# A graph-attention layer on one core: a 128-row column-sum operand and a reordered prologue

## The chip, the cores and the metric

The kernel runs on one core of a Trainium2 chip. The metric is the device time of one execution in microseconds (us). A core has TensorE (PE in the profile, its weight loads PEld), VectorE (DVE), ScalarE (ACT), GpSimd (POOL), and SyncE (SP), each with its own instruction stream, joined by semaphores. TensorE writes into PSUM, eight banks of 512 float32 columns; everything else lives in SBUF.

## The reference

```python
h = maximum(_layernorm(x), 0)          # x: 4096 x 128
h = h @ W                              # W: 128 x 128
s1, s2 = h @ a[:128, 0], h @ a[128:, 0]
e = leaky_relu(s1[:, None] + s2[None, :], 0.2)
attention = softmax(where(adj > 0, e, -9e15), axis=1)   # adj: 4096 x 4096 int32, sparse
out = x + elu(attention @ h)
```

The 64 MB adjacency matrix is read once. A row of adjacency without a single edge gets a uniform softmax, so its result is the mean of all rows of h.

## The kernel before

The 4096 nodes are 32 blocks of 128 (`T`). A **prologue** computes, by groups of four blocks (g = 0 to 7): moments of x (DVE L703, L709), the inverse deviation (`deviations`, ACT L519 and L521), normalised x (POOL L323, DVE L727), its transpose (PE `turn`, L369), the rectified transpose (`rectify`, ACT L529), the product with W and a (PE L398) and its evacuation to `hs` (`read_h`, ACT L536 or DVE L833). From `hs` come exponential factors `cqf`/`cqp`, and for each block t a scaled operand `gs[t]` as a float16 high part (`g_high`, ACT L546) and low part (`g_low`, DVE L826). `low` is a minimum over the first `RUN_GROUPS` groups; it is turned on TensorE (L410), and gives `bias_v`, which the factors `vf` need. `c_rows` holds the factors that all later output tiles need; POOL sends them through DRAM into `cp`.

The **main part** has four output tiles of 1024 nodes (s = 0 to 3; s = 1 to 3 are one hardware loop), each over 32 blocks jb. For a block ACT turns 128x1024 adjacency integers, brought by SP through a ring of 16 buffers, into `mask` (`sanitise`, L561), DVE makes the float32 weights `w` (L819) as a maximum and a minimum, and TensorE multiplies the high float16 half of w with both parts of gs (L430, 258 columns) and the low half with the high part (L433, 129 columns), for each of eight 128-node slices, one PSUM bank each (`products`). I call these two matmuls a pair; a block is eight pairs. Blocks go two at a time (`GB`), first four banks and then the other four.

In block 27 (`TINY_BLOCK`) each of the eight banks also gets a matmul of `tiny`, a constant bf16 operand of 64 rows, with `mean_rows` (L432): this adds a negligible multiple of the column sum of h, which decides only where a node has no edge. `mean_rows` is made in the prologue: TensorE multiplies `square`, the summed activations, with W (L453), ACT takes the high part (L610, 64 rows), DVE the residue (L850, rows 32 to 63).

The last `LAST` = 4 blocks of a tile go by quarters (two banks at a time, `quarters`), so that the first banks are finished earlier. Then ACT copies the high sums from PSUM in two halves (`copy_high`, L621; its place in ACT's stream is after block 5 of the next tile), DVE adds the low sums (`add_low`, L862; its place is after block 2 of the next tile), and only then does TensorE overwrite those banks. Later in the next tile DVE takes L876 and POOL adds x (L336). After tile 3 the same is done by quarters (ACT L665, DVE L895 to L912, POOL L347).

The first four blocks of tile 0 (`GB0`) are written out by hand, since their PSUM banks are still in use by the prologue: TensorE does blocks 0 and 1 on banks 0 to 3, then L453 and the transpose L455 for `c_rows`, then blocks 2 and 3 on banks 0 to 3, then all four on banks 4 and 5, and, once ACT and DVE have read banks 6 and 7, on those. Before that comes a warm-up of `WARM` transposes (L381). DVE's stream runs `weights(0, 0)`, group 6's `read_h`, then blocks 0 to 3, and waits for ACT's `mean_hi` before block 4. ACT has `mean_rows` and `c_rows` between mask 3 and mask 4.

Of the kernel before, what the change touches and what calls it, by code (L numbers as in the profile page):

```python
# [21 lines left out]
def gat_kernel(nc: bass.Bass, x: bass.AP, adj: bass.AP, adjT: bass.AP, W: bass.AP, wT: bass.AP, a: bass.AP,  # L22
# [4 lines left out]
    fp16 = mybir.dt.float16  # L27
# [39 lines left out]
    GB0 = 4  # L67
    LAST = 4
    WARM = 24
# [17 lines left out]
    with ctx:  # L87
# [19 lines left out]
        mean_rows = sb("mean_rows", [64, D], fp16)  # L107
        tiny = sb("tiny", [64, P], bf16)
# [134 lines left out]
        H_DVE = (6,)  # L243
        H_ACT = tuple(g for g in range(G) if g not in H_DVE)

        RUN_GROUPS = G // 2
# [7 lines left out]
        def h_tiles(g):  # L254

            v = ps[:, 2 + 2 * (g % 2):4 + 2 * (g % 2), :].rearrange("p b (k c) -> p (b k) c", k=2)
            return hs[:, g * GT:(g + 1) * GT, 0:HC], v[:, :, 0:HC]
# [45 lines left out]
        @block.gpsimd  # L303
        def _(pool):
            nc.gpsimd.memset(ident[:, :], 0.0).then_inc(ident_zero, 1)
            pool.wait_ge(ident_zero, 1)
            nc.gpsimd.affine_select(out=ident[:, :], in_=ident[:, :], compare_op=ALU.not_equal, fill=1.0,
                                    base=0, pattern=[[-1, P]], channel_multiplier=1).then_inc(ident_ready, 1)
            nc.gpsimd.memset(mean_rows[:, F:D], N * MEAN / 2)
            nc.gpsimd.memset(tiny[:, :], TINY / 32)  # L310
# [48 lines left out]
        @block.tensor  # L359
        def _(pe):  # L360
# [21 lines left out]

            pe.wait_ge(w_in, 32)
            pe.wait_ge(a_in, 16)
            nc.tensor.matmul(ps[:, 7, 0:2], wT_sb[:, :], a_sb[:, :], start=True, stop=True).then_inc(wa_mm, 1)
            turn(0)

            pe.wait_ge(ww_ready, 1)
            for g in range(G):
                if g + 1 < G:  # L390
                    turn(g + 1)

                pe.wait_ge(yT_ready, g + 1)

                if g >= 2:
                    wait_h(pe, g - 1)
                for k in range(GT):
                    last = nc.tensor.matmul(ps[:, 2 + 2 * (g % 2) + k // 2, (k % 2) * 256:(k % 2) * 256 + HC],  # L398
                                            yT[:, g % 2, k * P:(k + 1) * P], ww[:, :], start=True, stop=True)
                last.then_inc(h_mm, 1)  # L400
                if g == 2:

                    pe.wait_ge(cq_ready, 1)
                    c_wide(0)
                    c_wide(1)
                if g == 5:

                    pe.wait_ge(low_ready, 1)
                    pe.wait_ge(c_copied, 1)
                    nc.tensor.transpose(ps[:, 6, 0:P], low[:, :].to_broadcast([P, P]), ident[:, :]).then_inc(low_turned, 1)  # L410

            def products(s, first, jb, banks):
# [23 lines left out]
                elif banks[-1] == ST - 1:  # L436
# [9 lines left out]
            pe.wait_ge(consts_ready, 1)  # L446
            wait_h(pe, G - 1)
# [7 lines left out]
            nc.tensor.transpose(ps[0:T - ST, 7, 0:P], cqp[:, ST:T, 0], ident[:, :]).then_inc(rows_turned, 1)  # L455
            for jb in range(GB, GB0):
                products(0, True, jb, range(0, HB))
            wait_h(pe, G)
            for jb in range(GB0):
                products(0, True, jb, range(HB, HB + 2))  # L460
            pe.wait_ge(mean_ready, 1)
            pe.wait_ge(rows_ready, 1)
            for jb in range(GB0):
                products(0, True, jb, range(HB + 2, ST))
            for jb in range(GB0, T - LAST, GB):
                for half in range(2):
                    for k in range(GB):
                        products(0, True, jb + k, range(half * HB, (half + 1) * HB))
            quarters(0, True)
            with pe.Fori(1, S) as s:  # L470
                for jb in range(0, T - LAST, GB):
                    for half in range(2):
# [3 lines left out]
                        for k in range(GB):  # L476
                            products(s, False, jb + k, range(half * HB, (half + 1) * HB))
# [31 lines left out]
        def _(act):  # L509
# [55 lines left out]
            act.wait_ge(w_in, 32)  # L565
            nc.scalar.activation(square[:, :], wT_sb[:, :], ACT.Square, accum_out=norm2[:, :]).then_inc(norm_ready, 1)
# [4 lines left out]
            read_h(0)  # L571
            read_h(1)
# [3 lines left out]
            deviations(3)  # L576
            rectify(3)
            read_h(2)
            deviations(4)
            sanitise(0, 0, True)  # L580
            rectify(4)
            deviations(5)
            read_h(3)
            rectify(5)
            sanitise(0, 1, True)
            read_h(4)
            rectify(6)
            read_h(5)
# [15 lines left out]
            g_high(2)  # L604
# [51 lines left out]

            nc.scalar.activation(xm[:, :, :], xs[:, (S - 1) * ST:T, :], ACT.Identity, bias=-1.0).then_inc(xm_ready, 1)
# [29 lines left out]
        def _(dve):  # L687
# [78 lines left out]
            split(1, slice(0, ST))  # L766
# [3 lines left out]
            aggregate(4)  # L770
            moments(7)
# [50 lines left out]

            def g_low(t):
# [176 lines left out]
```

## Time and profile before

| | us |
|---|---|
| median of 3 runs | 220.44 (219.81 to 221.11) |
| the profiled execution | 221.06 |
| its span, first to last instruction | 219.3 |
| TensorE matmul busy | 204.2 (93%) |
| VectorE busy | 199.6 (91%) |
| ScalarE busy | 169.5 (77%) |
| GpSimd busy | 24.4 (11%) |

The profile is one execution; 1.76 us of it lie outside the span. A row of the timeline gives the start, the length, engine and source line, output and inputs, and in brackets how long the engine had been idle and what released it. TensorE's ends are modelled, so its pace is read from the distance between starts. DMA moves 418 GB/s up to about 80 us and 365 to 408 GB/s from there to 180 us.

### The profile page before, as it was taken

To read this page: it belongs to the slowest core of one execution; us is meant where nothing else is said; L and a number is where in the kernel's file an instruction comes from. 1 tells how busy PE (TensorE), PEld (TensorE's weight loads), DVE (VectorE), ACT (ScalarE), POOL (GpSimd) and SP (SyncE) were. 2 spreads that over 40 slices of the span, in tenths; PEclk is the share of its full clock that TensorE was granted. 3 is DMA by queue.
4 is the path that set the end of the run, shared out by engine and by line. 5 is a ranking of instruction groups with operands and counts; after the bars stand their busy time and mean duration, and the time that the engine had idled before them with its cause. 6 is when DMAs were issued, how large, how long until landed. Compare 5 with 4: busy or idle time off the path is not lost.

```text
span 219.3 us, 6188 instructions
## 1 busy us (share of the span) xinstructions
PE 204.2 (93%) x2215; PEld 178.4 (81%) x2215; DVE 199.6 (91%) x301; ACT 169.5 (77%) x275; POOL 24.4 (11%) x44
## 2 busy tenths in 40 slices
PE   6599969999999899999999999999999999999990
PEld 6488759888886789999877899998868999989680
DVE  2939899999999989999999699999996999999974
ACT  2349999999998199999881699998834999985042
POOL 1447011000000000004100000013000000050023
PEclk9859999999999999999999999999999999999997
DMA  6999999999999999999999999999999998011002
GB/s 161 372 418 422 415 419 421 422 418 417 421 416 418 415 412 391 385 345 392 383 419 418 368 332 395 343 360 401 406 412 420 291 413 321 0 51 45 0 1 100
DMA packets 20497, 73.25 MB, mean 334 GB/s; under 512 B 2420, under 2 KB 2688, under 8 KB 20352
## 3 DMA queue, kind: packets, MB, share of 16 engines
q1 hardware_dynamic: 19440, 69.74, 81.7%
q0 software_dynamic: 608, 3.16, 3.5%
q8 instruction: 10, 0.16, 0.3%
q10 hardware_dynamic: 432, 0.13, 0.2%
q14 instruction: 7, 0.06, 0.1%
HBM read 70.91 MB, written 2.11 MB: 333 GB/s over the span
## 4 chain that ended last, share of the span: by engine, by line
ACT 40%; PE 28%; issue 15%; DVE 11%; DMA 2%; POOL 1%; ACTq 0%; SPq 0%; DVEq 0%
ACT mask L561 25%; PE ps L430 15%; PE ps L433 9%; DVE w L819 7%; ACT gs L546 5%; ACT en L634 3%; ACT acc L636 3%; DMA xs<-in_x 2%; PE ps L398 2%; PE ps L432 2%; ACT hs L536 1%; ACT w L529 1%; PE ps L369 1%; POOL w L323 1%; DVE res L904 1%
## 5 line engine op out<-in xcount | busy, mean ns | idle before, releaser
L430 PE MATMUL ps<-gs,w 128*128 128x258 f16 x1024 | 176.5, 273 | 4.2 <-DVE gs L826 2.6
L433 PE MATMUL ps<-gs,w 128*128 128x129 f16 x1024 | 173.8, 220 | 0.0
L819 DVE SCALAR_TENSOR_TENSOR w<-cp,cqp,mask 128x1024 f32<-128x1024 bf16 (+1 forms) x124 | 158.0, 1327 | 1.0 <-ACT mask L561 0.6
L561 ACT ACTIVATE mask<-ring 128x1024 bf16<-128x1024 int32 x124 | 124.2, 1049 | 4.3 <-DVE w L819 2.4
L430 PEld LDWEIGHTS ps<-gs,w 128*128 128x128 f16 x1024 | 99.9, 98 | 21.0 <-DVE gs L826 6.2
L433 PEld LDWEIGHTS ps<-gs,w 128*128 128x128 f16 x1024 | 99.9, 98 | 2.1
L336 POOL TENSOR_TENSOR res<-en,xs 128x1024 f32<-128x1024 f32 x3 | 7.1, 2364 | 149.5 <-DVEq L879 149.5
L621 ACT COPY acc<-ps 128x516 f32<-128x516 f32 x6 | 3.5, 590 | 19.2 <-PE ps L433 19.2
L546 ACT ACTIVATE gs<-hs,vf 128x129 f16<-128x129 f32 x32 | 12.3, 392 | 0.0
L398 PE MATMUL ps<-ww,w 128*128 128x130 f32 x64 | 10.5, 317 | 1.0 <-ACT w L529 0.9
L323 POOL TENSOR_SCALAR w<-xs,rstd,shift 128x128 f32<-128x128 f32 x22 | 10.1, 472 | 10.3 <-DVE shift L716 9.1
L826 DVE SCALAR_TENSOR_TENSOR gs<-hs,vf,gs 128x129 f16<-128x129 f32 x32 | 11.1, 346 | 0.0
L703 DVE BATCH_NORM_STATS2 bst<-xs 128x6 f32<-128x128 f32 x32 | 6.9, 279 | 4.5 <-DMA xs<-in_x 4.4
L398 PEld LDWEIGHTS ps<-ww,w 128*128 128x128 f32 x64 | 9.5, 227 | 1.7 <-ACT w L529 1.7
L665 ACT COPY acc<-ps 128x258 f32<-128x258 f32 x4 | 1.5, 375 | 10.9 <-PE ps L433 10.9
L862 DVE TENSOR_TENSOR acc<-acc,ps 128x516 f32<-128x516 f32 x6 | 4.2, 693 | 4.9 <-ACT acc L621 4.9
L369 PE MATMUL ps<-ident,w 128*128 128x128 f32 x32 | 6.2, 328 | 1.5 <-POOL w L323 1.4
L636 ACT ACTIVATE acc<-acc,rt 128x128 f32<-128x128 f32 x24 | 7.6, 395 | 0.0
L634 ACT ACTIVATE en<-acc,rt 128x128 f32<-128x128 f32 x24 | 7.6, 391 | 0.0
L432 PE MATMUL ps<-mean_rows,tiny 64*128 64x129 f16 x32 | 7.3, 228 | 0.0
L432 PEld LDWEIGHTS ps<-mean_rows,tiny 64*128 64x128 bf16 x32 | 3.0, 93 | 5.0 <-issue 4.9
L536 ACT COPY hs<-ps 128x520 f32<-128x520 f32 x7 | 4.2, 596 | 3.4 <-PE ps L398 3.4
(78 smaller groups left out, 76.4 us busy)
## 6 DMA issues: line engine op xcount, KB each, us to landing
ring<-in_adjT SPq DMA_DIRECT2D x128, 512.0 KB, 10.3
xs<-in_x SPq DMA_DIRECT2D x3, 512.0 KB, 6.4
cp<-c_scratch POOLq DMA_DIRECT2D x1, 1536.0 KB, 10.3
out<-res POOLq DMA_DIRECT2D x3, 512.0 KB, 7.6
xs<-in_x SPq DMA_DIRECT2D x2, 256.0 KB, 3.6
out<-res SPq DMA_DIRECT2D x2, 256.0 KB, 2.0
wT_sb<-in_wT ACTq DMA_DIRECT2D x1, 64.0 KB, 4.3
ww<-in_W ACTq DMA_DIRECT2D x1, 64.0 KB, 5.6
```

What stands on the lines that cost most here:

```text
L323: last = nc.gpsimd.tensor_scalar(xn[:, g % XN, k, :], xs[:, t, :], rstd[:, t:t + 1], shift[:, t:t + 1], ALU.mult, ALU.add)
L369: last = nc.tensor.transpose(ps[:, g % 2, k * P:(k + 1) * P], xn[:, g % XN, k, :], ident[:, :])
L398: last = nc.tensor.matmul(ps[:, 2 + 2 * (g % 2) + k // 2, (k % 2) * 256:(k % 2) * 256 + HC], yT[:, g % 2, k * P:(k + 1) * P], ww[:, :], st ...
L430: nc.tensor.matmul(ps[:, i, 0:2 * D], hi, gs[:, jb, :], start=(jb == 0), stop=False)
L432: nc.tensor.matmul(ps[:, i, 0:D], tiny[:, :], mean_rows[:, :], start=False, stop=False)
L433: last = nc.tensor.matmul(ps[:, i, 0:D], lo, gs[:, jb, 0:D], start=False, stop=(jb == T - 1))
L546: nc.scalar.activation(gs[:, t, 0:D], hs[:, t, H0:HW], ACT.Copy, scale=vf[:, t:t + 1]).then_inc(g_hi, 1)
L561: nc.scalar.activation(mask[:, jb % MR, :], ring[:, jb % R, :], ACT.Relu, scale=LIFT).then_inc(mask_ready, 1)
L634: last = nc.scalar.activation(en[:, b, :], acc[:, b, 0:F], ACT.Exp, scale=rt[:, b:b + 1])
L636: last = nc.scalar.activation(acc[:, b, 0:F], acc[:, b, 0:F], ACT.Relu, scale=rt[:, b:b + 1])
L819: nc.vector.scalar_tensor_tensor(w[:, jb % WR, :], cp[:, bass.ds(s * SC, SC)], cqp[:, jb, 1:2], mask[:, jb % MR, :], ALU.max, ALU.min).the ...
L826: nc.vector.scalar_tensor_tensor(gs[:, t, D:2 * D], hs[:, t, H0:HW], vf[:, t:t + 1], gs[:, t, 0:D], ALU.mult, ALU.subtract).then_inc(g_lo, 1)
```

## The change

The line numbers of the kernel after are 4 to 16 higher than those of before. What changes:

- `tiny` and `mean_rows` have 128 rows in place of 64; `tiny`'s constant is halved, ACT writes 128 rows of `mean_rows`, DVE corrects rows 64 to 127.
- The last blocks of tile 0 alone go by quarters from two blocks before the end (`LAST0` = 2); tiles 1 to 3 keep four.
- `low` is a minimum over three groups in place of four, and is turned after group 4 in place of 5, into free columns of bank 3.
- Group 4's evacuation goes from ACT to DVE (`H_DVE` = 4 and 6).
- The warm-up has 30 transposes in place of 24, and 6, 14 and 10 matmuls of `tiny` by `tiny` stand before turn 0, after it, and after group 1's product (`WARM_TURN`).
- Orders on ACT and DVE are other, and ACT's square of W with its sum (L566) goes from the prologue to behind the last mask.
- TensorE does all of blocks 0 to 3 on banks 0, 1, 6 and 7 first, then the mean product and the transpose for `c_rows` (now in banks 4 and 5), then banks 2 and 3, then 4 and 5.

```diff
-    WARM = 24
+    LAST0 = 2
+    WARM = 30
+    WARM_TURN = (6, 14, 10)
...
-        mean_rows = sb("mean_rows", [64, D], fp16)
-        tiny = sb("tiny", [64, P], bf16)
+        mean_rows = sb("mean_rows", [P, D], fp16)
+        tiny = sb("tiny", [P, P], bf16)
...
-        H_DVE = (6,)
+        RUN_GROUPS = 3
+        H_DVE = (4, 6)
...
+            def keep_warm(n):
+
+                for _ in range(n):
+                    nc.tensor.matmul(ps[:, 6, 0:P], tiny[:, :], tiny[:, :], start=True, stop=True)
...
+            keep_warm(WARM_TURN[0])
             turn(0)
+            keep_warm(WARM_TURN[1])
...
+                if g == LOW_AT + 2:
+                    pe.wait_ge(bias_ready, 1)
...
-                    for jb in range(T - LAST, T):
-                        products(s, first, jb, range(quarter * QB, (quarter + 1) * QB))
+                    for jb in range(T - (LAST0 if first else LAST), T):
+                        products(s, first, jb, range(quarter * QB, (quarter + 1) * QB), quarter == 3)
...
-            for jb in range(GB):
-                products(0, True, jb, range(0, HB))
-
+            pe.wait_ge(yT_ready, G)
+            for jb in range(GB0):
+                products(0, True, jb, EARLY_BANKS)
+
+            wait_h(pe, G)
             pe.wait_ge(ysum_ready, 1)
-            pe.wait_ge(bias_ready, 1)
-            nc.tensor.matmul(ps[:, 6, 0:F], square[:, :], ww[:, H0:H1], start=True, stop=True).then_inc(mean_mm, 1)
+            nc.tensor.matmul(ps[:, 4, 0:F], square[:, :], ww[:, H0:H1], start=True, stop=True).then_inc(mean_mm, 1)
...
             deviations(0)
-            act.wait_ge(w_in, 32)
-            nc.scalar.activation(square[:, :], wT_sb[:, :], ACT.Square, accum_out=norm2[:, :]).then_inc(norm_ready, 1)
             deviations(1)
...
-            nc.scalar.mul(mean_rows[:, 0:F], ps[0:64, 6, 0:F], MEAN).then_inc(mean_hi, 1)
+            nc.scalar.mul(mean_rows[:, 0:F], ps[:, 4, 0:F], MEAN).then_inc(mean_hi, 1)
...
-            read_h(6)
+            read_h(4)
+            weights(0, 1, True)
             g_low(0)
-            weights(0, 1, True)
             g_low(1)
```

TensorE's stream around the product for the mean (L453 before, L468 after; `square` and `ww` are its operands, `gs` and `w` those of the pairs). Before:

```order
L430 MATMUL ps<-gs,w 128x258
L433 MATMUL ps<-gs,w 128x129
L453 MATMUL ps<-ww,square 128x128 [waits bias_ready,ysum_ready]
L455 MATMUL ps<-ident,cqp 24x128 [waits cq_ready]
L430 MATMUL ps<-gs,w 128x258 [waits w_ready,g_lo]
```

After, the last pairs of block 3 and what follows:

```order
L446 MATMUL ps<-gs,w 128x258 [waits w_ready,g_lo]
L449 MATMUL ps<-gs,w 128x129
L446 MATMUL ps<-gs,w 128x258
L449 MATMUL ps<-gs,w 128x129
L446 MATMUL ps<-gs,w 128x258
L449 MATMUL ps<-gs,w 128x129
L446 MATMUL ps<-gs,w 128x258
L449 MATMUL ps<-gs,w 128x129
L468 MATMUL ps<-ww,square 128x128 [waits ysum_ready,h_dve,h_act]
L470 MATMUL ps<-ident,cqp 24x128 [waits cq_ready]
```

The mean product stood behind two blocks' first half and now stands behind four, the last of which waits for block 3's weights and its g_low.

DVE's stream from its first block of weights to block 4's. Before:

```order
L819 SCALAR_TENSOR_TENSOR w<-cp,cqp,mask 128x1024 [waits mask_ready,c_copied]
L833 COPY hs<-ps 128x4x130 [waits h_mm]
L826 SCALAR_TENSOR_TENSOR gs<-hs,vf,gs 128x129 [waits g_hi]
L819 SCALAR_TENSOR_TENSOR w<-cp,cqp,mask 128x1024 [waits mask_ready]
L826 SCALAR_TENSOR_TENSOR gs<-hs,vf,gs 128x129 [waits g_hi]
...
L819 SCALAR_TENSOR_TENSOR w<-cp,cqp,mask 128x1024 [waits mask_ready]
L826 SCALAR_TENSOR_TENSOR gs<-hs,vf,gs 128x129 [waits g_hi]
L850 SCALAR_TENSOR_TENSOR mean_rows<-ps,mean_rows 32x128 [waits mean_hi]
L819 SCALAR_TENSOR_TENSOR w<-cp,cqp,mask 128x1024 [waits mask_ready]
```

After:

```order
L830 SCALAR_TENSOR_TENSOR w<-cp,cqp,mask 128x1024 [waits mask_ready,c_copied]
L838 COPY hs<-ps 128x4x130 [waits h_mm]
L830 SCALAR_TENSOR_TENSOR w<-cp,cqp,mask 128x1024 [waits mask_ready]
L843 SCALAR_TENSOR_TENSOR gs<-hs,vf,gs 128x129 [waits g_hi] x2
L853 TENSOR_REDUCE ysum<-ysum 128x1 [waits yT_ready]
L854 COPY square<-ysum 128x128 [waits dve_step]
L838 COPY hs<-ps 128x4x130 [waits h_mm]
L830 SCALAR_TENSOR_TENSOR w<-cp,cqp,mask 128x1024 [waits mask_ready]
L843 SCALAR_TENSOR_TENSOR gs<-hs,vf,gs 128x129 [waits g_hi]
L750 TENSOR_SCALAR cqp<-cqf 128x48 [waits cq_exp]
L753 SCALAR_TENSOR_TENSOR cqp<-cqf,cqp 128x48 [waits cq_hi]
...
L863 SCALAR_TENSOR_TENSOR mean_rows<-ps,mean_rows 64x128 [waits mean_hi]
```

DVE has one evacuation more among the first four blocks, and the wait for `mean_hi` keeps its place ahead of block 4.

ACT's stream from the factors `vf` to mask 4 keeps its tail: mask 3, one `gs`, the two reads of PSUM that wait for TensorE, mask 4. Group 4's evacuation has left ACT, and group 5's now stands behind the first two `gs`.

## Rows read from the trace of the kernel before

**Rows 1.** The page's first part: busy us, share of the span, instructions.
```profile
PE 204.2 (93%) x2215; PEld 178.4 (81%) x2215; DVE 199.6 (91%) x301; ACT 169.5 (77%) x275; POOL 24.4 (11%) x44
```
**Rows 2.** Timeline of ACT: copies of the high sums, tiles 1 and 2.
```profile
122.77 0.59 ACT L621 COPY acc<-ps 128x516 f32<-128x516 f32 x1 [2.08 <-PE ps L433]
...
168.27 0.59 ACT L621 COPY acc<-ps 128x516 f32<-128x516 f32 x1 [2.08 <-PE ps L433]
```
**Rows 3.** Timeline of DVE: the end of tile 1 and start of tile 2.
```profile
117.04 3.66 DVE L819 SCALAR_TENSOR_TENSOR w<-cp,cqp,mask 128x1024 f32<-128x1024 bf16 x3
...
123.39 0.69 DVE L862 TENSOR_TENSOR acc<-acc,ps 128x516 f32<-128x516 f32 x1 [1.97 <-ACT acc L621]
```
**Rows 4.** Timeline of PE in block 27 of tile 0, and past it.
```profile
70.44 0.27 PE L430 MATMUL ps<-gs,w 128*128 128x258 f16 x1
70.65 0.23 PE L432 MATMUL ps<-mean_rows,tiny 64*128 64x129 f16 x1
...
70.87 0.27 PE L430 MATMUL ps<-gs,w 128*128 128x258 f16 x1
...
71.04 0.27 PE L430 MATMUL ps<-gs,w 128*128 128x258 f16 x1
```
**Rows 5.** The page's costliest groups: busy, mean ns; idle before, releaser.
```profile
L430 PEld LDWEIGHTS ps<-gs,w 128*128 128x128 f16 x1024 | 99.9, 98 | 21.0 <-DVE gs L826 6.2
...
L432 PEld LDWEIGHTS ps<-mean_rows,tiny 64*128 64x128 bf16 x32 | 3.0, 93 | 5.0 <-issue 4.9
```
**Rows 6.** Timeline of PE: tile 0's last block, and a wait within tile 1.
```profile
72.69 0.28 PE L430 MATMUL ps<-gs,w 128*128 128x258 f16 x1 [0.66 <-DVE gs L826]
...
77.09 0.28 PE L430 MATMUL ps<-gs,w 128*128 128x258 f16 x1
...
105.09 0.29 PE L430 MATMUL ps<-gs,w 128*128 128x258 f16 x1 [0.29 <-DVE w L819]
```
**Rows 7.** Timeline of DVE: tile 0's end and tile 1's first four blocks.
```profile
72.55 3.67 DVE L819 SCALAR_TENSOR_TENSOR w<-cp,cqp,mask 128x1024 f32<-128x1024 bf16 x3
...
78.47 1.28 DVE L819 SCALAR_TENSOR_TENSOR w<-cp,cqp,mask 128x1024 f32<-128x1024 bf16 x1
```
**Rows 8.** The 1 us stretches' busy (x) of PE, PEld, DVE, ACT, POOL; PEclk; DMA.
```profile
8.00:9.00 1.00, 0.55 (x4) 0.31 (x4) 1.00 (x8) 0.59 (x2) 0.52 (x2) 0.91 1.04 401
9.00:10.00 1.00, 0.08 (x1) 0.11 (x2) 0.97 (x11) 0.28 (x2) 0.82 (x2) 0.50 1.00 356
```
**Rows 9.** Timeline of PE in the prologue.
```profile
13.40 1.94 PE L398 MATMUL ps<-ww,w 128*128 128x130 f32 x8
...
19.49 1.06 PE L398 MATMUL ps<-ww,w 128*128 128x130 f32 x8
...
28.34 0.44 PE L453 MATMUL ps<-ww,square 128*128 128x128 f32 x2
```
**Rows 10.** Timeline of ACT: masks 3 and 4 of tile 0.
```profile
28.22 1.04 ACT L561 ACTIVATE mask<-ring 128x1024 bf16<-128x1024 int32 x1
...
29.76 1.05 ACT L561 ACTIVATE mask<-ring 128x1024 bf16<-128x1024 int32 x1
```
**Rows 11.** Timeline of DVE: block 3's weights and g_low, and block 4's weights.
```profile
29.66 1.28 DVE L819 SCALAR_TENSOR_TENSOR w<-cp,cqp,mask 128x1024 f32<-128x1024 f32 x1
30.85 0.35 DVE L826 SCALAR_TENSOR_TENSOR gs<-hs,vf,gs 128x129 f16<-128x129 f32 x1
...
31.55 1.28 DVE L819 SCALAR_TENSOR_TENSOR w<-cp,cqp,mask 128x1024 f32<-128x1024 f32 x1
```
**Rows 12.** Timeline of DVE from its last weights to the last quarter's sum.
```profile
208.03 0.22 DVE L882 TENSOR_REDUCE ext<-hs 128x1 f32<-128x64 f32 x1
...
210.24 0.42 DVE L895 TENSOR_TENSOR acc<-acc,ps 128x258 f32<-128x258 f32 x1 [1.25 <-ACT acc L665]
...
214.27 0.42 DVE L895 TENSOR_TENSOR acc<-acc,ps 128x258 f32<-128x258 f32 x1
```
**Rows 13.** Timeline of ACT behind the last mask.
```profile
209.83 0.38 ACT L665 COPY acc<-ps 128x258 f32<-128x258 f32 x1 [9.29 <-PE ps L433]
```

More of the change, by code:

```diff
@@ L67, in gat_kernel @@
     GB0 = 4
+    LOW_AT = 4
     LAST = 4
-    WARM = 24
+    LAST0 = 2
+    WARM = 30
+    WARM_TURN = (6, 14, 10)
     EARLY = 4
@@ L254, in h_tiles @@
         def h_tiles(g):
-            v = ps[:, 2 + 2 * (g % 2):4 + 2 * (g % 2), :].rearrange("p b (k c) -> p (b k) c", k=2)
-            return hs[:, g * GT:(g + 1) * GT, 0:HC], v[:, :, 0:HC]
+            v = ps[:, 2 + 2 * (g % 2):4 + 2 * (g % 2), 0:2 * HC].rearrange("p b (k c) -> p b k c", k=2)
+            return hs[:, g * GT:(g + 1) * GT, 0:HC].rearrange("p (b k) c -> p b k c", k=2), v
         def wait_h(eng, n):
@@ L309, in _ @@
             nc.gpsimd.memset(mean_rows[:, F:D], N * MEAN / 2)
-            nc.gpsimd.memset(tiny[:, :], TINY / 32)
+            nc.gpsimd.memset(tiny[:, :], TINY / 64)
             nc.gpsimd.memset(hs[:, :, H1:HW], 1.0).then_inc(consts_ready, 1)
@@ L385, in _ @@
             nc.tensor.matmul(ps[:, 7, 0:2], wT_sb[:, :], a_sb[:, :], start=True, stop=True).then_inc(wa_mm, 1)
+            pe.wait_ge(consts_ready, 1)
+            keep_warm(WARM_TURN[0])
             turn(0)
+            keep_warm(WARM_TURN[1])
             pe.wait_ge(ww_ready, 1)
@@ L396, in _ @@
                     wait_h(pe, g - 1)
+                if g == LOW_AT + 2:
+                    pe.wait_ge(bias_ready, 1)
                 for k in range(GT):
-                    last = nc.tensor.matmul(ps[:, 2 + 2 * (g % 2) + k // 2, (k % 2) * 256:(k % 2) * 256 + HC],
+                    last = nc.tensor.matmul(ps[:, 2 + 2 * (g % 2) + k // 2, (k % 2) * HC:(k % 2 + 1) * HC],
                                             yT[:, g % 2, k * P:(k + 1) * P], ww[:, :], start=True, stop=True)
                 last.then_inc(h_mm, 1)
+                if g == 1:
+                    keep_warm(WARM_TURN[2])
                 if g == 2:
@@ L405, in _, with products @@
                     c_wide(1)
-                if g == 5:
+                if g == LOW_AT:
                     pe.wait_ge(low_ready, 1)
-                    pe.wait_ge(c_copied, 1)
-                    nc.tensor.transpose(ps[:, 6, 0:P], low[:, :].to_broadcast([P, P]), ident[:, :]).then_inc(low_turned, 1)
-            def products(s, first, jb, banks):
+                    nc.tensor.transpose(ps[:, 3 + 2 * (LOW_AT % 2), 512 - P:512], low[:, :].to_broadcast([P, P]),
+                                        ident[:, :]).then_inc(low_turned, 1)
+            def products(s, first, jb, banks, ends=False):
                 if banks[0] == 0:
@@ L435, in products @@
                     last.then_inc(acc_done, 1)
-                elif banks[-1] == ST - 1:
+                elif ends:
                     last.then_inc(w_used, 1)
@@ L441, in quarters @@
                 for quarter in range(4):
-                    for jb in range(T - LAST, T):
-                        products(s, first, jb, range(quarter * QB, (quarter + 1) * QB))
+                    for jb in range(T - (LAST0 if first else LAST), T):
+                        products(s, first, jb, range(quarter * QB, (quarter + 1) * QB), quarter == 3)
             pe.wait_ge(c_copied, 2)
-            pe.wait_ge(consts_ready, 1)
-            wait_h(pe, G - 1)
-            for jb in range(GB):
-                products(0, True, jb, range(0, HB))
+            pe.wait_ge(yT_ready, G)
+            for jb in range(GB0):
+                products(0, True, jb, EARLY_BANKS)
+            wait_h(pe, G)
             pe.wait_ge(ysum_ready, 1)
-            pe.wait_ge(bias_ready, 1)
-            nc.tensor.matmul(ps[:, 6, 0:F], square[:, :], ww[:, H0:H1], start=True, stop=True).then_inc(mean_mm, 1)
+            nc.tensor.matmul(ps[:, 4, 0:F], square[:, :], ww[:, H0:H1], start=True, stop=True).then_inc(mean_mm, 1)
             pe.wait_ge(cq_ready, 2)
[L455 to L458, printed above, removed]
+            nc.tensor.transpose(ps[0:T - ST, 5, 0:P], cqp[:, ST:T, 0], ident[:, :]).then_inc(rows_turned, 1)
             for jb in range(GB0):
-                products(0, True, jb, range(HB, HB + 2))
+                products(0, True, jb, LATE_BANKS[0])
             pe.wait_ge(mean_ready, 1)
@@ L463, in _ @@
             for jb in range(GB0):
-                products(0, True, jb, range(HB + 2, ST))
-            for jb in range(GB0, T - LAST, GB):
+                products(0, True, jb, LATE_BANKS[1], True)
+            for jb in range(GB0, T - LAST0, GB):
                 for half in range(2):
                     for k in range(GB):
-                        products(0, True, jb + k, range(half * HB, (half + 1) * HB))
+                        products(0, True, jb + k, range(half * HB, (half + 1) * HB), half == 1)
             quarters(0, True)
@@ L476, in _ @@
                         for k in range(GB):
-                            products(s, False, jb + k, range(half * HB, (half + 1) * HB))
+                            products(s, False, jb + k, range(half * HB, (half + 1) * HB), half == 1)
                 quarters(s, False)
@@ L571, in _ @@
             read_h(0)
+            deviations(3)
             read_h(1)
@@ L575, in _ @@
             rectify(2)
-            deviations(3)
+            deviations(4)
             rectify(3)
             read_h(2)
-            deviations(4)
+            deviations(5)
+            rectify(4)
             sanitise(0, 0, True)
-            rectify(4)
-            deviations(5)
+            rectify(5)
             read_h(3)
-            rectify(5)
+            rectify(6)
             sanitise(0, 1, True)
-            read_h(4)
-            rectify(6)
-            read_h(5)
+            rectify(7)
             act.wait_ge(bias_ready, 1)
@@ L596, in _ @@
             g_high(1)
+            read_h(5)
             sanitise(0, 2, True)
+            g_high(2)
             read_h(7)
-            act.wait_ge(h_act, len(H_ACT))
-            act.wait_ge(h_dve, len(H_DVE))
+            wait_h(act, G)
             factors(slice(ST, T))
@@ L609, in _ @@
             act.wait_ge(mean_mm, 1)
-            nc.scalar.mul(mean_rows[:, 0:F], ps[0:64, 6, 0:F], MEAN).then_inc(mean_hi, 1)
+            nc.scalar.mul(mean_rows[:, 0:F], ps[:, 4, 0:F], MEAN).then_inc(mean_hi, 1)
             act.wait_ge(rows_turned, 1)
-            nc.scalar.copy(c_rows, ps[0:T - ST, 7, 0:P]).then_inc(rows_ready, 1)
+            nc.scalar.copy(c_rows, ps[0:T - ST, 5, 0:P]).then_inc(rows_ready, 1)
             def copy_high(s):
@@ L655, in _ @@
                 masks(s, False)
+            act.wait_ge(w_in, 32)
+            act.wait_ge(mean_mm, 1)
+            nc.scalar.activation(square[:, :], wT_sb[:, :], ACT.Square, accum_out=norm2[:, :]).then_inc(norm_ready, 1)
             nc.scalar.activation(xm[:, :, :], xs[:, (S - 1) * ST:T, :], ACT.Identity, bias=-1.0).then_inc(xm_ready, 1)
@@ L770, in _ @@
             aggregate(4)
+            split(1, slice(0, ST))
             moments(7)
@@ L775, in _ @@
             normalise(6)
-            c_copy(0)
             shifts(5)
             normalise(G - 1)
-            wait_h(dve, RUN_GROUPS)
+            dve.wait_ge(h_act, RUN_GROUPS)
             nc.vector.tensor_reduce(low[:, :], hs[:, 0:RUN_GROUPS * GT, NS2], AX.X, ALU.min).then_inc(low_ready, 1)
+            c_copy(0)
             c_copy(1)
             dve.wait_ge(low_turned, 1)
-            step(nc.vector.tensor_reduce(runmin[:, :], ps[:, 6, 0:P], AX.X, ALU.min))
+            step(nc.vector.tensor_reduce(runmin[:, :], ps[:, 3 + 2 * (LOW_AT % 2), 512 - P:512], AX.X, ALU.min))
             nc.vector.tensor_scalar(bias_v[:, :], runmin[:, :], LOGSCALE, None, ALU.add).then_inc(bias_ready, 1)
@@ L821, in weights, with read_h @@
                         mask[:, jb % MR, :], ALU.max, ALU.min).then_inc(w_ready, 1)
+            def read_h(g):
+                dve.wait_ge(h_mm, g + 1)
+                to, of = h_tiles(g)
+                nc.vector.tensor_copy(to, of).then_inc(h_dve, 1)
             def g_low(t):
@@ L843, in _ @@
             nc.vector.tensor_copy(square[:, :], ysum[:, G:G + 1].to_broadcast([P, P])).then_inc(ysum_ready, 1)
+            read_h(6)
+            weights(0, 2, True)
+            g_low(2)
             split(2, slice(ST, T))
-            for jb in range(2, GB0):
-                weights(0, jb, True)
-                g_low(jb)
+            weights(0, 3, True)
+            g_low(3)
             dve.wait_ge(mean_hi, 1)
-            nc.vector.scalar_tensor_tensor(mean_rows[32:64, 0:F], ps[32:64, 6, 0:F], MEAN, mean_rows[32:64, 0:F],
+            nc.vector.scalar_tensor_tensor(mean_rows[64:P, 0:F], ps[64:P, 4, 0:F], MEAN, mean_rows[64:P, 0:F],
                                            ALU.mult, ALU.subtract).then_inc(mean_ready, 1)
```

9 lines of the change are left out of this document (1 added, 8 removed).

## The prediction

> **What bounds the kernel now.** I read three views. The page's first part [rows 1] has TensorE and DVE both above 90% busy, which names no bound. The timelines of the three looped tiles do: ACT's copy of the high sums comes every 168.27 − 122.77 = 45.50 us [rows 2], each time on TensorE's last matmul, for which ACT had been idle 2.08 us. DVE stands idle 1.97 us behind that copy [rows 3]. So a looped tile lasts as long as TensorE needs, and DVE would need 45.50 − 1.97 = 43.53 us. Inside a tile TensorE waits once, 0.29 us, for weights in block 21 [rows 6], those that DVE makes while POOL and L876 are at work. TensorE is the bound by only 2 us a tile. Tile 0 is another matter: DVE has g_low beside the weights, 1.46 us a block by the steps of its timeline (31.55 to 72.55 us for 28 blocks, [rows 11, 7]), against 1.33 us of TensorE's, so DVE sets tile 0.
>
> **The 128-row operand.** In block 27 TensorE's starts are 0.43 us apart from one bank to the next (70.44 to 70.87), where a plain pair takes 0.17 (70.87 to 71.04) [rows 4]. A plain pair is closer to 0.167 us: 26 of them lie between 72.69 and 77.09 [rows 6], with a wait under 0.1 us at the end. So L432 costs 0.267 us. The pair's 387 columns in 0.167 us give 0.43 ns a column; 129 columns by themselves would be 0.056 us. The other 0.21 us is a stop on either side: L432 starts 0.21 us after L430 in place of 0.11, and its weight loads were idle for 0.16 us on average with no releaser (4.9 us over 31, [rows 5]). The only operand in the main part with 64 rows is this one. If 128 rows remove the stop, 8 × 0.21 = 1.69 us go from each tile; three tiles make 5.06 us. In tile 0 the same saving lies under DVE's pace and is worth nothing. Bounds for the added matmul: 0.056 us (columns alone) and 0.267 us (nothing changes); I take 0.056, the plain pair's pace, which has the same rows and overlaps its loads.
>
> The row leaves open whether the stop comes of the rows or of the change from float16 to bf16, which stays. The Trainium skill, "TensorEngine Tiling (Array Packing)", Key Properties, says that a change of tiling mode drains TensorE, and a 64-row operand is such a mode. By that the whole stop goes; by the other reading none of it.
>
> **Then DVE is the bound, nearly.** A looped tile would be 45.50 − 1.69 = 43.81 us of TensorE's against 43.53 of DVE's. Both also wait for each other at the hand-over, which must be followed through.
>
> **Prologue.** Two things help. First the clock: TensorE's granted clock is 0.91 of full in 8 to 9 us and 0.50, the lower level, in 9 to 10 [rows 8], after a second with little work, and the product of group 1 then takes 1.94 us, where a later group's takes 1.06 [rows 9]. The added warm-up (6 transposes and 6 and 14 small matmuls around turn 0) fills the gap ahead of 10 us, in which TensorE is busy 0.08 us of one. With the full clock group 1's product ends about 1.3 us earlier, at 14.0 (not 1.75 earlier, since POOL's normalised x is late next). Second, ACT loses group 4's evacuation, about 0.6 us by the copy of like size [rows 2]. ACT is packed from 16 us on. But it will now wait about 0.7 us in two places for TensorE's transposes. I put mask 3 at 28.22 − 1.3 − 0.6 + 0.7 = 27.0 [rows 10], ready at 28.1, so block 3's weights start at 28.1 in place of 29.66 [rows 11]. The second evacuation on DVE (0.65) does not show, as DVE waits for mask 3 anyway.
>
> Then a **new wait** gives it back. L453's product now stands behind all four blocks' pairs. Block 3's pairs need g_low(3), which ends 1.54 us after the weights' start (29.66 to 31.20, [rows 11]). Four pairs are 0.67, the product 0.44 [rows 9], the transpose and the two short ACT reads together about 0.4. Only then does ACT begin mask 4, 1.04 us. Sum: 1.54 + 0.67 + 0.44 + 0.4 + 1.04 = 4.1 us from block 3's weights to block 4's, where it is 1.89 now (29.66 to 31.55). Block 4 starts at 28.1 + 4.1 = 32.2, **0.65 us later** than 31.55. Queued behind the waiting ACT read is mask 4, and DVE waits for it. At best DVE's own packed order allows block 3 at 27.6, so +0.2. If the clock falls all the same, the small matmuls run at half pace and group 1 ends no earlier: 29.2 + 4.1 = 33.3, +1.7. Ends: +0.2 and +1.7; a gain would need block 3 before 27.4.
>
> **Tile 0's end.** DVE's first weights of tile 1 move from 72.55 to 73.2, its first sum from 76.22 to 76.9. TensorE, with `LAST0` = 2, has after block 31 half the quarters: from 73.35, 0.33 + 3 × 0.67 = 2.3, done at 75.7 instead of about 77.0 [rows 6]. It cannot start tile 1 before DVE's first sum at 77.6 (77.09 before), but the second sum no longer waits for its copy: tile 1's block 3 starts on DVE at 78.15 in place of 78.47 [rows 7]. So of the 1.3 us that TensorE saves here only 0.3 reach DVE, after paying the 0.65.
>
> **Tiles 1 to 3.** DVE needs 105.09 − 78.47 = 26.6 us from its block 3 to the weights of block 21 [rows 6, 7]. TensorE needs 27.3 us from its start of a tile (20.5 blocks of 1.333) and 15.8 from there to the end (11.5 blocks and 8 × 0.056).
> Tile 1: TensorE 77.7 + 27.3 = 105.0, DVE 104.75; end 105.0 + 15.8 = 120.8 (before 122.7).
> Tile 2: DVE's first sum ends at 121.0, TensorE starts at 121.1; DVE's second sum waits 0.5 us for the copy, block 3 at 122.15, block 21 at 148.75, end 164.5 (before 168.2).
> Tile 3: start 165.1, both at 192.4; end 208.2, where it is 168.2 + 45.5 = 213.7 now, 5.5 less.
>
> **The tail.** Before the first sum of the last quarters DVE checks value ranges (from 208.03, 0.96 us, [rows 12]), now hidden by an idle 1.25 us. With DVE's last weights at 204.4 these end at 205.3, after the first quarter's copy (204.7), so the first sum comes at 205.3 instead of 210.24: 4.9 earlier. The sums of the four quarters keep DVE's own spacing (210.24 to 214.27), so the span ends 5.0 us earlier. The square of W lies in ACT's idle 9.29 us [rows 13], at no cost; without that cover 0.5 us.
>
> Sum: −5.5 for the main part with the prologue's +0.65 in it, +0.5 for the tail: **−5.0**. Against the profiled execution 221.06 − 5.0 = 216.1 with a span of 214.3; against the median 220.44 − 5.0 = 215.4.
>
> **Rivals.**
> *The clock falls again* (chance 0.17): transposes already ran before it fell. Block 4 at +1.7; DVE carries 1.0 more into tile 1, and all follows: 216.4.
> *The prologue gains after all* (0.10): block 3 starts before 27.4, or the mean product comes through sooner. With block 4 one us earlier than now everything moves by up to 1.65: 213.8.
> *The stop stays* (0.07), since it is the type that changes: TensorE is bound as before, a tile is 45.4 us, only hand-overs move: 220.5, between 220.0 and 221.0. For it: the rows can't tell. Against: a drain explains both sides of the 64-row matmul.
> *Slower* (0.04): a weight load doesn't overlap when it takes the same rows as the running matmul. Place: block 27. Three loads of 0.098 us [rows 5] and 516 columns (0.22) in a row give 0.51 us a bank for 0.43, 24 × 0.08 = 1.9 us more, with 0.65 × about half of the prologue's delay: 222.6. It decides from 0.46 us a bank on. Against it: the plain pair has two such loads in 0.17 us altogether [rows 4], so they do overlap.
> The skill's "TensorE: Matmul & The Clock Gate", part 3, The mechanism, says in its list that loads overlap with running matmuls only when the row groups differ; by that this rival would hold, and the pairs of this trace speak against it.
>
> **How the numbers follow.** Likeliest, 215.4, chance 0.62; its own range, from the prologue's ends (+0.2, +1.7) and 0.03 us of doubt in the added matmul (24 × 0.03), is 214.8 to 216.9. The range 213.5 to 217.3 adds the other prologue case and leaves out the last two. A run of this kernel tells 0.5%, 1.1 us, from no change. Faster by more: 0.62 + 0.17 + 0.10 = 0.89; within: 0.07; slower: 0.04.
>
> **What would show it.** Block 27's starts 0.22 apart and no idle before L432's counterpart's loads; looped tiles of 43.7 us; ACT idle some 2.5 us before mask 4 and block 4's weights near 32.2; group 1's product near 1.06 us; DVE's wait at the second sum near 0.5 us in tile 2 and none at the first sum of the tail. The prediction would be wrong if the 0.43 stays, if DVE slows at its weights, or if block 4 comes after 34.

## The result and the profile after

The changed kernel takes 217.34 us (median of 4, 216.57 to 217.57), the one before 220.39 us (219.81 to 221.11) beside it: ratio 0.985, 95% interval 0.982 to 0.989. That is faster by 3.05 us, where 5.0 were forecast (215.4 us, range 213.5 to 217.3). The median lies at the range's upper edge, 0.04 us past it. The profiled execution took 217.32 us, its span is 215.7.

Block 27 of tile 0, on TensorE's timeline after, answers to [rows 4] (L448 is the column sum's matmul, L446 the first of the pair; cuts are marked with dots):

```profile
68.65 0.27 PE L446 MATMUL ps<-gs,w 128*128 128x258 f16 x1
68.76 0.22 PE L448 MATMUL ps<-mean_rows,tiny 128*128 128x129 f16 x1
...
68.87 0.27 PE L446 MATMUL ps<-gs,w 128*128 128x258 f16 x1
```

From bank to bank it is 0.22 us in place of 0.43. The 128-row matmul adds 0.055 us, as its columns alone do, and starts 0.11 us after L446 instead of 0.21.

The hand-overs, on ACT's timeline after, answer to [rows 2] (first halves left out):

```profile
76.92 0.59 ACT L629 COPY acc<-ps 128x516 f32<-128x516 f32 x1 [0.74 <-PE ps L449]
...
122.12 0.59 ACT L629 COPY acc<-ps 128x516 f32<-128x516 f32 x1 [2.08 <-PE ps L449]
...
165.94 0.59 ACT L629 COPY acc<-ps 128x516 f32<-128x516 f32 x1 [2.08 <-PE ps L449]
```

165.94 − 122.12 = 43.82 us for a looped tile, where it was 45.50. From tile 0 to tile 1 it is 45.20 (76.92 to 122.12), because TensorE is done early with tile 0 and then has to wait for DVE's first sum before it may start tile 1:

```profile
78.77 0.28 PE L446 MATMUL ps<-gs,w 128*128 128x258 f16 x1 [1.89 <-DVE acc L875]
```

DVE's timeline after, beside [rows 3]:

```profile
121.29 0.68 DVE L875 TENSOR_TENSOR acc<-acc,ps 128x516 f32<-128x516 f32 x1
122.74 0.69 DVE L875 TENSOR_TENSOR acc<-acc,ps 128x516 f32<-128x516 f32 x1 [0.77 <-ACT acc L629]
123.35 1.28 DVE L830 SCALAR_TENSOR_TENSOR w<-cp,cqp,mask 128x1024 f32<-128x1024 bf16 x1
```

DVE's wait at the second sum is down from 1.97 to 0.77 us, and to 0.41 a tile later: the two engines are nearly tied. The prologue is where the forecast was short. DVE's timeline after, beside [rows 11] (L863 is its part of `mean_rows`):

```profile
28.54 1.29 DVE L830 SCALAR_TENSOR_TENSOR w<-cp,cqp,mask 128x1024 f32<-128x1024 f32 x1 [0.75 <-ACT mask L573]
29.75 0.35 DVE L843 SCALAR_TENSOR_TENSOR gs<-hs,vf,gs 128x129 f16<-128x129 f32 x1
32.09 0.29 DVE L863 SCALAR_TENSOR_TENSOR mean_rows<-ps,mean_rows 64x128 f16<-64x128 f32 x1 [1.99 <-ACT mean_rows L618]
33.23 1.28 DVE L830 SCALAR_TENSOR_TENSOR w<-cp,cqp,mask 128x1024 f32<-128x1024 f32 x1 [0.85 <-ACT mask L573]
```

Block 4 begins at 33.23 us, 1.68 later than before and 1.0 later than forecast. On ACT and TensorE's timelines the same place reads:

```profile
31.77 0.28 ACT L618 ACTIVATE mean_rows<-ps 128x128 f16<-128x128 f32 x1 [2.97 <-PE ps L468]
...
32.15 1.05 ACT L573 ACTIVATE mask<-ring 128x1024 bf16<-128x1024 int32 x1
```
```profile
30.15 0.28 PE L446 MATMUL ps<-gs,w 128*128 128x258 f16 x1 [1.81 <-DVE gs L843]
...
31.00 0.74 PE L468 MATMUL ps<-ww,square 128*128 128x128 f32 x2
```

ACT stands 2.97 us with mask 4 behind it, waiting for the mean product; TensorE stands 1.81 us for block 3's g_low; and the product then takes 0.74 us instead of the 0.44 of [rows 9]. The table of stretches of the kernel after shows why (start and end, length, TensorE's busy time and instructions, PEclk, DMA share, GB/s):

```profile
29.00:30.00 1.00, 0.00 (x0) 1.00 1.04 426
30.00:31.00 1.00, 0.85 (x8) 0.81 0.99 397
31.00:32.00 1.00, 1.00 (x7) 0.50 1.06 434
```

The granted clock fell to the lower of its two levels, 1.2 GHz, behind the idle stretch.

### The profile page after: what moved, and what is told of

The parts are those of the page before. It is cut to its first block, busy times and chain, and to the rows that moved or that the text cites. A ratio compares the mean times of both kernels' runs of the same rounds, so it can differ in the third digit from the quotient of the medians.

```text
span 215.7 us, 6259 instructions
## 1 busy us (share of the span) xinstructions
PE 199.2 (92%) x2251; PEld 179.8 (83%) x2251; DVE 200.1 (93%) x302; ACT 169.7 (79%) x274; POOL 24.3 (11%) x44
## 4 chain that ended last, share of the span: by engine, by line
PE 32%; ACT 31%; DVE 15%; issue 15%; DMA 3%; POOL 2%; DVEq 1%; SPq 0%; ACTq 0%; POOLq 0%
ACT mask L573 19%; PE ps L446 18%; PE ps L449 9%; DVE w L830 9%; ACT gs L558 5%; DMA xs<-in_x 3%; PE ps L412 2%; ACT en L642 2%; ACT acc L644 2%; POOL w L327 1%; PE ps L373 1%; ACT hs L548 1%; DVE res L917 1%; DVE gs L843 1%; DVE acc L908 1%
## 5 line engine op out<-in xcount | busy, mean ns | idle before, releaser
L446 PE MATMUL ps<-gs,w 128*128 128x258 f16 x1024 | 176.5, 274 | 5.5 <-DVE acc L875 2.3
L446 PEld LDWEIGHTS ps<-gs,w 128*128 128x128 f16 x1024 | 100.3, 98 | 22.7 <-DVE gs L843 6.3
L412 PE MATMUL ps<-ww,w 128*128 128x130 f32 x64 | 8.8, 280 | 1.8 <-issue 0.7
L412 PEld LDWEIGHTS ps<-ww,w 128*128 128x128 f32 x64 | 7.8, 191 | 2.6 <-issue 1.8
L385 PE MATMUL ps<-ident 128*128 128x128 f32 x30 | 5.9, 390 | 1.7 <-POOL ident L311 1.7
L385 PEld LDWEIGHTS ps<-ident 128*128 128x128 f32 x30 | 5.7, 212 | 1.7 <-POOL ident L311 1.7
L448 PE MATMUL ps<-mean_rows,tiny 128*128 128x129 f16 x32 | 7.0, 218 | 0.0
L373 PE MATMUL ps<-ident,w 128*128 128x128 f32 x32 | 4.9, 276 | 1.5 <-POOL w L327 1.1
L541 ACT ACTIVATE w<-ps 128x512 f32<-128x512 f32 x8 | 4.7, 591 | 1.9 <-PE ps L373 1.7
```

The costliest lines, as they stand in the source:

```text
L385: nc.tensor.transpose(ps[:, 7, 0:P], ident[:, :], ident[:, :])
L446: nc.tensor.matmul(ps[:, i, 0:2 * D], hi, gs[:, jb, :], start=(jb == 0), stop=False)
```

## The experiments

Eleven runs, each with the kernel before on the same chip: 220.67 us (median of 13) beside the first four, 220.28 (of 10) beside e5 to e8, and one execution of 221.63 beside e9 to e11. The edits are shown in part; cuts are marked with dots.

**e1: the operands at 64 rows again.**

```diff
-        mean_rows = sb("mean_rows", [P, D], fp16)
-        tiny = sb("tiny", [P, P], bf16)
+        mean_rows = sb("mean_rows", [64, D], fp16)
+        tiny = sb("tiny", [64, P], bf16)
...
```

The constant in `tiny`, ACT's read and DVE's rows go back with them.

> The changed kernel with only the column sum's operands put back to 64 rows. Theory (the 64-row operand stops TensorE 0.21 us a bank, and this is the whole gain; the prologue's new order costs about 1.7 us at block 4 of tile 0): block 27's starts 0.43 us apart again, looped tiles TensorE-bound at 45.4 to 45.5 us, and with TensorE's start of tile 1 at about 78.8 us instead of 77.1 less the waits that go, a time of 221.3 us (220.6 to 222.0), level with the kernel before or slightly slower. Rival (the other edits brought part of the gain): below 219.5 us.

Measured: 221.21 us (10 executions), 1.003 of before (1.000 to 1.006). Block 27's starts:

```profile
67.81 0.27 PE L446 MATMUL ps<-gs,w 128*128 128x258 f16 x1
68.02 0.23 PE L448 MATMUL ps<-mean_rows,tiny 64*128 64x129 f16 x1
...
68.25 0.27 PE L446 MATMUL ps<-gs,w 128*128 128x258 f16 x1
```

0.44 us (67.81 to 68.25), against 0.43 before. ACT's second copies of tiles 1 and 2 are 45.50 us apart again (122.76 and 168.26). With 64 rows all the rest of the change together brings nothing; it costs 0.5 us by the medians.

**e2: the kernel before with 128 rows alone.**

```diff
-        mean_rows = sb("mean_rows", [64, D], fp16)
-        tiny = sb("tiny", [64, P], bf16)
+        mean_rows = sb("mean_rows", [P, D], fp16)
+        tiny = sb("tiny", [P, P], bf16)
...
```

> The kernel before with only the operands of 128 rows. Theory (the rest of the change costs more than it brings): prologue as before, block 4's weights at 31.6 us, looped tiles about 43.7 us, time 215.6 us (215.0 to 216.3), faster than the whole change at 217.3. Rival (LAST0 and the prologue's order are needed for the gain): 217.5 us or more.

Measured: 215.19 us (214.58, 215.17, 215.22 and 217.1), ratio 0.978 (0.971 to 0.986). The one edit gives 5.5 us by the medians, more than the whole change; one of the four executions, 217.1, gives 3.6. With 128 rows the rest of the change costs 2.1 us (217.34 − 215.19). The profiled execution's block 4 came at 30.46 us, 1.1 earlier than [rows 11] and than expected, though the prologue is the same. The granted clock differs there: before, it stands at 0.50 in every stretch from 9 to 15 us, in e2 only in those from 10 to 13, and group 2's product starts at 15.76 us where it was 16.86. In the profiles alone, then, about 1.1 us of e2's gain (spans 219.3 and 213.5) goes with how long the clock was low and not with the edit.

**e3: the mean product back behind block 1.**

```diff
-            for jb in range(GB0):
+            for jb in range(GB):
                 products(0, True, jb, EARLY_BANKS)
...
             nc.tensor.transpose(ps[0:T - ST, 5, 0:P], cqp[:, ST:T, 0], ident[:, :]).then_inc(rows_turned, 1)
+            for jb in range(GB, GB0):
+                products(0, True, jb, EARLY_BANKS)
```

> The changed kernel with the product for the mean and the transpose put behind blocks 0 and 1 of TensorE's stream, ahead of blocks 2 and 3, as the kernel before had them. Theory (ACT's 3 us wait before mask 4 is the new wait for that product, and it is on the path): the wait goes, block 4's weights start near 30.3 us instead of 33.2, the shift of 2.9 us reaches the end, time 214.4 us (213.8 to 215.4). Rival (DVE's added evacuation, or the lower clock around 31 us, holds block 4): block 4 stays above 32 us, time above 216.3.

Measured: 214.30 us (214.14 to 214.44), ratio 0.972 (0.968 to 0.977). On ACT's timeline the wait is gone, and on DVE's block 4 starts at 30.12:

```profile
28.38 0.25 ACT L620 ACTIVATE mean_rows<-ps 128x128 f16<-128x128 f32 x1
28.54 0.24 ACT L622 COPY en<-ps 24x128 f32<-24x128 f32 x1
28.68 1.05 ACT L575 ACTIVATE mask<-ring 128x1024 bf16<-128x1024 int32 x1
```
```profile
30.12 1.28 DVE L832 SCALAR_TENSOR_TENSOR w<-cp,cqp,mask 128x1024 f32<-128x1024 f32 x1
```

3.1 us gained at block 4 arrive at the end as 3.04 us. This is the fastest version by the medians: it beats both kernels, and is 0.9 us below e2's median. The 3.1 us hold the wait and the fall of the clock behind it; e4 parts them.

**e4: TensorE kept busy in its wait before block 3.** The result of the added matmuls is not used.

```diff
-            for jb in range(GB0):
+            for jb in range(GB0 - 1):
                 products(0, True, jb, EARLY_BANKS)
 
             wait_h(pe, G)
+            for _ in range(32):
+                nc.tensor.matmul(ps[:, 4, 0:P], tiny[:, :], tiny[:, :], start=True, stop=True)
+            products(0, True, GB0 - 1, EARLY_BANKS)
```

> The changed kernel with 32 small matmuls of constants, result unused, in TensorE's wait before block 3's pairs. Theory (the fall of the granted clock at about 30.5 us costs only the slower mean product and last pairs, some 0.5 us; the order costs the rest): clock 1.00 throughout, mean product 0.44 us instead of 0.74, block 4's weights at 32.8 instead of 33.2 us, time 216.9 us (216.4 to 217.3). Rival (the clock is the larger part): block 4 below 32.2 us, time below 216.2.

Measured: 216.58 us (216.53 to 217.73). The clock stays at 1.00 and the product takes 0.44 us:

```profile
30.60 0.44 PE L472 MATMUL ps<-ww,square 128*128 128x128 f32 x2
```

Block 4 starts at 32.48, 0.75 earlier than in the changed kernel: 0.53 of it lies between block 3's weights and block 4's (28.32 to 32.48 is 4.16 us, for 4.69), the rest in block 3 itself, which started 0.22 earlier before any of this. Three of the changed kernel's four executions have a mean clock of 0.989 to 0.990 and take 217.3 to 217.6; the fourth has 0.994 and takes 216.57, as e4 does. So the fall of the clock costs 0.5 us at block 4 in the profiles and at most 0.8 us by the times; the order itself costs 2.3 us more (216.58 − 214.30, to e3).

**e5: four blocks by quarters at the end of tile 0, on top of e3.**

```diff
-    LAST0 = 2
+    LAST0 = 4
```

> e3_mean_early with four blocks by quarters at the end of tile 0, too, instead of two. Theory (LAST0 saves TensorE 1.3 us there, of which only DVE's idle time at the second sum, 0.9 us, is a gain, and half of that is lost again because TensorE starts tile 1 behind DVE's first sum either way): DVE idle about 0.9 us before the second sum of tile 0, its block 3 of tile 1 at 76.8 instead of 76.0, and the time 0.5 to 0.8 us above e3's 214.3: 214.9 us. Rival (tile 0's end is hidden by the wait at the next hand-over): 214.3 us.

Measured: 215.94 us (214.83 to 216.79), ratio 0.981 (0.977 to 0.985), 1.0 above what was expected. The profiled execution took 214.85 us, 0.6 above e3, with DVE idle 0.92 us before tile 0's second sum and block 3 of tile 1 at 77.03 for e3's 76.03, as expected. But the six executions fell into two groups: 214.83 to 215.25 us at a mean clock of 0.993 to 0.994, and 216.62 to 216.79 at 0.984 to 0.986. None of e3's, e7's and e8's is as long; one of e8's has a mean clock of 0.985 too, and took 214.88. Three more executions of e5's kernel were profiled.

> The kernel of e5_early_quarters4, looked at again, to find where its longer executions (216.6 to 216.8 us, mean granted clock 0.984 to 0.986) differ from the shorter ones (214.8 to 215.3 us, 0.993). Theory: with four blocks by quarters TensorE has two idle stretches of 0.95 and 1.08 us close together at 68.7 to 71.3 us, where e3_mean_early has one of 0.33, and in some executions the clock falls to half behind them; such an execution shows PEclk 0.50 for some 4 us from about 70 us on, TensorE's end of tile 0 about 2 us later, and 216.7 us. Rival: the clock differs in the prologue (9 to 31 us) and block 4 comes later than 30.1 us.

> As e9_quarters4_look2, another execution: theory and rival as there. An execution of 214.8 to 215.3 us shows a clock of 1.00 from 31 us on by either.

> As e9_quarters4_look2, another execution: theory and rival as there.

e10 and e11 took 214.95 and 215.15 us at a mean clock of 0.994. e9 took 216.11 at 0.983, and its timeline and stretches of TensorE read:

```profile
69.39 0.28 PE L446 MATMUL ps<-gs,w 128*128 128x258 f16 x1 [0.95 <-DVE gs L845]
70.97 0.40 PE L446 MATMUL ps<-gs,w 128*128 128x258 f16 x1 [1.08 <-DVE gs L845]
```
```profile
70.00:71.00 1.00, 0.03 (x1) 0.86 1.03 422
71.00:72.00 1.00, 1.00 (x7) 0.50 1.03 422
...
74.00:75.00 1.00, 1.00 (x13) 0.93 1.01 414
```

Its block 4 came at 29.83, no later than e3's, so the rival falls. e10 and e11 have the same two waits (0.95 and 1.08 us) and a clock of 1.00 behind them. The fall costs e9 1.5 us at the end of tile 0, where 2 were expected: ACT's second copy is at 77.03 against e10's 75.88, though e9's block 4 was 0.37 earlier. The executions of 216.6 to 216.8 us were not profiled; that they are of the same kind is not shown. So `LAST0` = 2 saves 0.6 us, and puts one idle stretch of 0.33 us in place of those two. It also makes a new one, TensorE's 1.89 us before tile 1; in the profiles of the changed kernel, e3, e4, e6, e7 and e8 the clock stays at 1.00 behind both.

**e6: no added warm-up, on top of e3.**

```diff
-    WARM = 30
-    WARM_TURN = (6, 14, 10)
+    WARM = 24
+    WARM_TURN = (0, 0, 0)
```

> e3_mean_early with 24 transposes of warm-up and none of the 30 small matmuls. Theory (they keep the granted clock up through groups 0 and 1, worth 1.1 us at block 4): clock at 0.50 of full for some stretch between 9 and 16 us, group 1's product 1.9 us instead of 1.1, block 4's weights 0.6 to 1.4 us later than e3's 30.1, time 215.3 us. Rival (ACT and POOL set the prologue, the clock is hidden): block 4 at 30.1 and 214.3 us.

Measured: 215.38 us (214.11 to 215.83), 1.1 above e3. The stretch from 8 to 12 us, and group 0's product:

```profile
8.00:12.00 4.00, 3.05 (x15) 0.50 1.02 406
```
```profile
11.04 1.94 PE L412 MATMUL ps<-ww,w 128*128 128x130 f32 x8
```

Group 1's product took 1.63 us, for 1.06 in the changed kernel. Block 4 started at 31.44, 1.3 later than e3's. The warm-up does keep the clock up, and is worth 1.1 us by the medians on top of e3. The fastest execution, 214.11 at a mean clock of 0.993, was as fast as e3.

**e7: the square of W back in the prologue, on top of e3.**

```diff
             deviations(0)
+            act.wait_ge(w_in, 32)
+            nc.scalar.activation(square[:, :], wT_sb[:, :], ACT.Square, accum_out=norm2[:, :]).then_inc(norm_ready, 1)
             deviations(1)
...
-            act.wait_ge(w_in, 32)
-            act.wait_ge(mean_mm, 1)
-            nc.scalar.activation(square[:, :], wT_sb[:, :], ACT.Square, accum_out=norm2[:, :]).then_inc(norm_ready, 1)
```

> e3_mean_early with ACT's square of W and its sum back in the prologue, before the second group's deviations. Theory (DVE's next steps wait for the moments of group 2 and TensorE's product with a, so ACT has 0.5 us to spare there): no change at block 4, 214.3 us (within 0.3). Rival (ACT sets the early prologue): 0.5 us later, 214.8 us.

Measured: 214.47 us (214.09 to 214.63), 0.17 from e3: no difference that can be told.

**e8: group 4's evacuation back on ACT, on top of e3.**

```diff
-        H_DVE = (4, 6)
+        H_DVE = (6,)
...
             read_h(3)
+            act.wait_ge(bias_ready, 1)
+            read_h(4)
             rectify(6)
...
             weights(0, 0, True)
-            read_h(4)
```

> e3_mean_early with group 4's evacuation back on ACT, behind group 3's and behind the bias (it reads a bank that the turned minimum uses). Theory (ACT is the packed engine, DVE waits 0.75 us for mask 3): mask 3 and block 4's weights 0.4 to 0.6 us later, time 214.8 us. Rival (an evacuation is as dear on DVE, which is the bound of tile 0): 214.0 us or less.

Measured: 214.78 us (214.60 to 215.06), 0.5 above e3; DVE's block 4 at 31.06 against 30.12, 0.9 later, where 0.4 to 0.6 were expected. ACT is the packed engine of the late prologue, and moving an evacuation of 0.6 us to DVE gains about that. The added wait for the bias (0.15 us of ACT) is in these numbers too.

What `RUN_GROUPS` = 3 and the other new orders on ACT and DVE bring by themselves, no run separates.

## Why the prediction was right, and where it fell short

**The 128-row operand: right in mechanism and size.** Forecast 0.22 us a bank and 5.06 us over three tiles. Measured 0.22, and 1.68 us for a looped tile (45.50 to 43.82) for the forecast 1.69. Alone it gave 5.5 us by the medians (e2), for the 5.0 forecast; between e1 and the change it is 3.9 us (221.21 − 217.34), since in e1 the late block 4 hides behind TensorE (ACT's copy of tile 1 is at 122.76, as before the change), while with 128 rows it shows. The type stayed bf16 and the stop went, so it was the rows, not the change of type: the rival that the stop stays is refuted. The Trainium skill's sentence in "TensorEngine Tiling (Array Packing)", Key Properties, that a change of tiling mode drains TensorE, agrees with these traces: 0.21 us over the columns' time with 64 rows, none with 128.

**The rival of loads that don't overlap: refuted.** The added 128-row load hides: 0.055 us for load and matmul together. The rule in "TensorE: Matmul & The Clock Gate", Part 3, The mechanism, of the Trainium skill, that loads overlap only where row groups differ, doesn't hold for these float16 and bf16 loads of all 128 rows: three matmuls with their three loads (96 to 98 ns each) take 0.22 us together.

**DVE as the next bound, nearly: right.** Looped tile 43.7 forecast, 43.82 measured. DVE's second wait in tile 2 was forecast at 0.5 us, and was 0.77.

**The new wait in the prologue: right in place and mechanism, mis-sized.** The step that failed is the term "4.1 us from block 3's weights to block 4's": it measured 4.69 (28.54 to 33.23). Its product was taken at 0.44 us and the pairs at 0.17, at the full clock, though the same term has these pairs wait for g_low(3), so that TensorE must stand idle just ahead of them; that this idle time, 1.81 us, could cost the clock was left out. In the profile the clock falls there: the product takes 0.74, the last pair and the transpose are slower too. In e1 and e4, where the clock stays up, the same chain is 28.04 to 32.20 and 28.32 to 32.48, 4.16 us each, near the forecast 4.1. e1 has the same wait of 1.81 us and keeps the clock, so with the same order the fall was not certain. I had asked only what the clock does at the prologue's start. Another 0.44 us is block 3 itself, at 28.54 instead of 28.1; e1, with the same prologue, has 28.04 and e4 28.32, so this is scatter between executions.

**The sum.** The span came out at 215.7 for 214.3. Of the 1.4 us, 1.0 is block 4 (33.23 for 32.2). DVE's block 3 of tile 1 is at 79.14 for 78.15, that is still 1.0; that of tile 2 at 123.35 for 122.15, 1.2; the first sum of the tail at 206.58 for 205.3, 1.3. The last 0.2 to 0.4 us are hand-overs rounded down. The times miss by more, 217.34 for 215.4, by a step of the last sum: it takes the 5.0 us, worked out from the profiled execution, from the median too. That execution of the kernel before (221.06) was 0.6 us longer than the median of its kernel, with the clock low from 9 to 15 us; the profiled one of the changed kernel (217.32) was at its median. On the profiled executions the miss is 1.2 us (217.32 for 216.1). And the likeliest case's own range, 214.8 to 216.9, does not hold the result; redone from its terms it is 215.0 to 217.1. The stated range comes within 0.04 us of it only by the width added for other cases.

**Tile 0's end: right.** DVE's two sums follow one another without a wait, and TensorE waits 1.89 us for the first. e5 and e3 put `LAST0` at 1.00 us at DVE's block 3 of tile 1, for 0.97 in the forecast (0.32 gained after paying 0.65), and at 0.6 us at the end. What four blocks by quarters do to the clock in e9 I had not seen.

**The tail and the square of W: right.** The first sum follows the range checks at once, and the square costs nothing at its new place (e7). The prediction put no gain on taking it out of the prologue; e7 shows none.

**The case of a falling clock** was a rival for the first stretch, 8 to 16 us, at 0.17. There the warm-up worked (e6), though group 1's product ended 1.05 us earlier (14.29 for 15.34) in place of 1.3; the clock fell 20 us later. The rival's block 4, 33.3, is met (33.23) by luck: its mechanism, group 1 at half pace, did not happen.

## What to carry to other kernels

Look for the odd matmul out: one whose operand has fewer rows than its neighbours can cost five times its columns, and padding it to 128 rows was the whole gain of this change. When an instruction is moved behind others on one engine, follow who reads its result and what stands behind that reader: the mean product was wanted by no one soon, but ACT's read of it stood ahead of mask 4, and putting it back gave another 3.0 us. And test the parts of a change apart: here one line gave more than all of them together. Where a forecast adds an idle stretch to TensorE, price what comes behind it at both levels of the clock.

## What the runs showed of the hardware

A matmul of 129 columns with a 64-row operand between 128-row ones cost 0.267 us at the full clock, 0.21 us more than the 0.055 us of the same matmul with 128 rows.

The granted clock can fall in the middle of a kernel behind short waits, in some executions and not in others. It fell after 1.81 us idle in the changed kernel, while e1 with the same wait kept it, and all profiles with `LAST0` = 2 and 128 rows kept it through the 1.9 us before tile 1. It fell after two waits of 0.95 and 1.08 us in e9, while e5, e10 and e11 with the same waits kept it. The pairs in the stretches at 0.50 start 0.32 us apart (32.07 to 32.39 after) in place of 0.17.

Much of the scatter of the kernel before goes with the clock: of the 23 executions beside e1 to e8, those at a mean clock of 0.985 or less took 220.6 to 222.3 us, those at 0.990 or more 219.6 to 220.5. The profiled one of before has its fall in the prologue, and e2's shows a shorter one there. Which executions are hit was not settled.
